# Experts behind the first five processed in an order made on the chip from their token counts

**Profiler page.** The page is one execution under the profiler, slowest core; times in us unless marked ns, Lnnn a source line. Parts: engine busy times, 40 slices in busy tenths (PEclk is TensorE's granted clock), DMA queues, the critical chain, the costliest instruction groups (busy, mean ns, idle before and its releaser), DMA issues.

```text
span 461.8 us, 7867 instructions
## 1 busy us (share of the span) xinstructions
PE 363.8 (79%) x1598; PEld 257.8 (56%) x1599; DVE 274.5 (59%) x694; ACT 237.3 (51%) x489; POOL 187.1 (41%) x172
## 2 busy tenths in 40 slices
PE   3960005689995999999989999999999999998600
PEld 2320003365443556665657888878888888876400
DVE  0898996599995641896453233356494976735100
ACT  2779838537425745760362433455685965825200
POOL 4050000073241065671775334667475444244241
PEclk9995555979997999996999999999999999999965
DMA  7930000040000273141339858888989789653551
GB/s 224 385 135 0 0 1 0 0 184 2 0 1 1 84 280 116 51 144 67 140 115 311 286 145 226 183 201 174 226 171 243 229 280 292 203 62 49 71 71 23
DMA packets 25054, 62.05 MB, mean 134 GB/s; under 512 B 5120, under 2 KB 6400, under 8 KB 22976
## 3 DMA queue, kind: packets, MB, share of 16 engines
q1 hardware_dynamic: 16288, 40.94, 25.5%
q0 software_dynamic: 8736, 20.77, 23.0%
HBM read 42.70 MB, written 19.01 MB: 134 GB/s over the span
## 4 chain that ended last, share of the span: by engine, by line
DMA 33%; PE 27%; DVE 14%; issue 11%; ACT 5%; POOL 4%; POOLq 2%; SPq 1%; DVEq 0%; ACTq 0%
DMA out<-y,row_i 14%; DMA out<-y_late,row_i 10%; PE ps_gu L908 6%; DMA out<-y,last_rows 4%; PE ps_s L856 4%; PE ps_y L926 3%; PE ps_s L840 3%; DVE ctx_sb L1130 3%; DMA xg<-z_dram,tok_i 3%; PE ps_m L869 2%; PE ps_s L854 2%; DMA out<-y_late,last_rows 2%; POOL out L494 1%; POOLq L485 1%; POOL xg L475 1%
## 5 line engine op out<-in xcount | busy, mean ns | idle before, releaser
L1305 DVE TENSOR_TENSOR w_low<-w_raw,w_high (+1 forms) x48 | 58.3, 1248 | 14.5 <-ACT w_high L687 13.6
L892 PE MATMUL ps_gu<-w_high,xh 128*128 x156 | 64.5, 414 | 0.5 <-DVE xl L1386 0.5
L894 PE MATMUL ps_gu<-w_high,xl 128*128 x156 | 61.1, 392 | 0.0
L893 PE MATMUL ps_gu<-w_low,xh 128*128 x156 | 60.9, 390 | 0.0
L475 POOL DMA_INDIRECT xg<-z_dram,tok_i x39 | 44.7, 1147 | 22.7 <-DVE hb L1394 13.4
L687 ACT ACTIVATE w_high<-w_raw (+1 forms) x48 | 48.6, 1051 | 10.4 <-issue 6.7
L1386 DVE TENSOR_TENSOR xl<-ps_s,xh 128x512 fp32r<-128x512 f32 x39 | 26.8, 688 | 44.0 <-ACT xh L710 38.3
L452 POOL TENSOR_TENSOR hb<-sg,upc 128x256 f32<-128x256 f32 x16 | 15.5, 966 | 64.8 <-ACT upc L667 64.8
L1394 DVE SCALAR_TENSOR_TENSOR hb<-ps_gu,xg,sg 128x256 f32<-128x256 f32 x39 | 18.9, 484 | 36.3 <-ACT sg L752 31.1
L447 POOL TENSOR_SCALAR z_sb<-x_sb,rstd,nb 128x512 f32<-128x512 f32 x16 | 14.1, 896 | 63.2 <-DVE nb L1258 58.7
L494 POOL DMA_INDIRECT out<-y_late,row_i x14 | 22.7, 1624 | 37.6 <-DMA out<-y,row_i 13.1
(11 more groups left out here) (233 smaller groups left out, 797.7 us busy)
## 6 DMA issues: line engine op xcount, KB each, us to landing
w_raw<-in_L_ffn_experts_gate_up SPq DMA_DIRECT2D x16, 1024.0 KB
w_raw<-in_L_ffn_experts_down SPq DMA_DIRECT2D x16, 512.0 KB
x_sb<-in_x SPq DMA_DIRECT2D x4, 1024.0 KB, 9.4
z_dram<-z_sb SPq DMA_DIRECT2D x16, 256.0 KB, 2.5
out<-x_sb SPq DMA_DIRECT2D x1, 2048.0 KB, 7.6
out<-x_sb SPq DMA_DIRECT2D x2, 1024.0 KB
xg<-z_dram,tok_i POOLq DMA_INDIRECT x39
w_sh<-in_L_ffn_shared_gate_w SPq DMA_DIRECT2D x1, 512.0 KB, 12.9
```

What stands on the lines that cost most here:

```text
L892: mm(bank, high[:, ks], w_of(w[0], k), start=(k == 0), stop=False)
L893: mm(bank, high[:, ks], w_of(w[1], k), start=False, stop=False)
L894: last = mm(bank, low[:, ks], w_of(w[0], k), start=False, stop=(k == n - 1))
L1305: v.tensor_tensor(low[:, cs], raw(e)[:, cs], high[:, cs].bitcast(f32), ALU.subtract).then_inc(wl_rd, 1)
```

**Timings so far.**

| what | value |
| --- | --- |
| median of three runs | 462.77 us (460.99 to 465.31) |
| profiled execution: its own time | 463.85 us |
| profiled execution: its span | 461.8 us |
| TensorE busy | 363.8 us, 79% |
| VectorE / ScalarE / GpSimd busy | 274.5 / 237.3 / 187.1 us |
| chain of waits, by engine | DMA 33%, TensorE 27%, VectorE 14%, issue 11% |
| TensorE busy from 260 to 400 us | 139.5 of 140 us, granted clock 1.00 |
| last weight load issued | 395.67 us |
| last matmul begins near | 437 us |

**Task.**

```python
scores = sigmoid(x @ gate_w)
_, selected = top_k(scores + expert_bias[None, :], 2)
top_scores = take_along_axis(scores, selected, axis=1)
top_scores = top_scores / (top_scores.sum(-1, keepdims=True) + 1e-20)
shared = silu(x @ shared_gate_w) * (x @ shared_up_w) @ shared_down_w
comb = zeros((T, E)).at[arange(T)[:, None], selected].add(top_scores)
for e in range(E):
    g, u = split(x @ experts_gate_up[e], 2, axis=-1)
    routed = routed + comb[:, e:e + 1] * (silu(g) * u @ experts_down[e])
return shared + routed
```

**Change tried.** The first five experts keep their places. The other eleven are ranked by token count on VectorE and put into places so that the rank r (0 is the greatest) goes to place max(2r - 11, 10 - 2r): many and few in turn, the greatest last. Tile counts, starts, the table of experts and the addresses of the weight loads follow the new places.

```diff
+ASIS = RING
+MOVED = E - ASIS
             def load_expert(e, done=None):
                 dst = raw(e)
+                if not isinstance(e, int) or e >= ASIS:
+                    e = sp.value_load(eid_i[0:1, bass.ds(e, 1)], min_val=0, max_val=E - 1)
...
             sp.wait_ge(o_st, 32)
+            sp.wait_ge(tab_rd, 4)
             for e in range(RING, LOADED):
...
-            sp.wait_ge(tab_rd, 4)
             with sp.Fori(LOADED, E) as e:
...
+            iota(place_no[:], [[1, MOVED]])
...
-                for c in range(3):
+                for c in range(4):
                     last = mm(ps_m[0:1, TE + c * 64:TE + c * 64 + TABLE], tab[:, c:c + 1], ident[:, 0:TABLE], start=True, stop=True)
...
+            def place_experts():
+                st.link(v.scalar_tensor_tensor(at_e[:], incl[:, ASIS:, T - 1], float(E), iota_e[:, ASIS:], ALU.mult, ALU.add))
+                st.link(v.tensor_tensor(here, at_e[:, :].unsqueeze(1).to_broadcast([P, MOVED, MOVED]),
+                                        at_e[:, :].unsqueeze(2).to_broadcast([P, MOVED, MOVED]), ALU.is_gt))
+                st.link(v.tensor_reduce(at_e[:], here, AX.X, ALU.add))
+                st.link(v.tensor_scalar(at_e[:], at_e[:], 2.0, -float(MOVED), ALU.mult, ALU.add))
+                st.mark(v.tensor_scalar(here_w[:, 0, :], at_e[:], -1.0, -1.0, ALU.mult, ALU.add))
+                st.mark(v.tensor_copy(ntp[:, 0:ASIS], ntl[:, 0:ASIS]))
+                st.done()
+                st.link(v.tensor_tensor(at_e[:], at_e[:], here_w[:, 0, :], ALU.max))
+                st.link(v.tensor_tensor(here, place_no[:, :].unsqueeze(2).to_broadcast([P, MOVED, MOVED]),
+                                        at_e[:, :].unsqueeze(1).to_broadcast([P, MOVED, MOVED]), ALU.is_equal))
+                st.link(v.tensor_tensor(here_w, here, ntl[:, ASIS:].unsqueeze(1).to_broadcast([P, MOVED, MOVED]), ALU.mult))
+                st.link(v.tensor_reduce(ntp[:, ASIS:], here_w, AX.X, ALU.add))
+                st.link(v.tensor_tensor_scan(tend[:], ones_e[:], ntp[:], 0.0, ALU.mult, ALU.add))
+                st.link(v.tensor_tensor(ntp[:], tend[:], ntp[:], ALU.subtract))
+                st.mark(v.tensor_copy(tst[:, 0:ASIS], ntp[:, 0:ASIS]))
+                st.mark(v.tensor_tensor(here_w, here.rearrange("p q e -> p e q"),
+                                        ntp[:, ASIS:].unsqueeze(1).to_broadcast([P, MOVED, MOVED]), ALU.mult))
+                st.done()
+                st.link(v.tensor_reduce(tst[:, ASIS:], here_w, AX.X, ALU.add))
...
             st.link(v.tensor_scalar(ntl[:], ntl[:], 1.0, None, ALU.max))
-            st.link(v.tensor_tensor_scan(tend[:], ones_e[:], ntl[:], 0.0, ALU.mult, ALU.add))
-            st.link(v.tensor_tensor(tst[:], tend[:], ntl[:], ALU.subtract))
+            place_experts()
...
+            st.mark(v.tensor_copy(eid[:, 0:ASIS], iota_e[:, 0:ASIS]))
+            st.mark(v.tensor_tensor(here_w, here, iota_e[:, ASIS:].unsqueeze(1).to_broadcast([P, MOVED, MOVED]), ALU.mult))
...
+            st.mark(v.tensor_reduce(eid[:, ASIS:], here_w, AX.X, ALU.add))
...
+            st.mark(v.tensor_copy(eid_i[:], eid[0:1, :]))
+            st.mark(v.scalar_tensor_tensor(junk_e[:, 3, :], iota_e[:], tab[:, 0:1], eid[:], ALU.is_equal, ALU.mult,
+                                           accum_out=tab[:, 3:4]))
...
             def gate(t, c):
-                e = d.value_load(te_i[0:1, bass.ds(t, 1)], min_val=0, max_val=E - 1)
+                e = d.value_load(share_i[0:1, bass.ds(t, 1)], min_val=0, max_val=E - 1)
```

More of the change, by code:

```diff
@@ L185, in build @@
         when = sb("when", [P, 2, E])
[L186 to L189, removed]
+        place_no = sb("place_no", [P, MOVED])
+        at_e = sb("at_e", [P, MOVED])
+        eid = sb("eid", [P, E])
+        eid_i = sb("eid_i", [1, E], i32)
+        ntp = sb("ntp", [P, E])
+        tab = sb("tab", [P, 6])
+        junk_e = sb("junk_e", [P, 4, E])
+        tables = sb("tables", [1, 4, TABLE], i32)
+        te_i, next_i, more_i, share_i = (tables[:, k, :] for k in range(4))
         groups_f = sb("groups_f", [1, 2])
@@ L257, in build @@
         cmp_f = r2[:, 2 * TE:3 * TE].rearrange("p (e j) -> p e j", e=E)
+        here, here_w = (r2[:, 3 * TE + 128 * k:3 * TE + 128 * k + MOVED * MOVED].rearrange("p (q e) -> p q e", e=MOVED) for k in range(2))
         ohB = [r3[:, k * T * P // 2:(k + 1) * T * P // 2].bitcast(bf16).rearrange("p (b t) -> p b t", t=T) for k in range(2)]
@@ L817, in _ @@
             mm(ps_m[:, 0:P], wq[:], wk[:], start=True, stop=True).then_inc(m_mm, 1)
-            pe.wait_ge(consts, 13)
+            pe.wait_ge(consts, 14)
             pe.wait_ge(ctx_ld, 16)
@@ L1115, in brackets @@
                 v.tensor_tensor(ln_b[:, hs], nmean[:, 0, hs], nt_[:, 0, hs], ALU.mult).then_inc(ln_rd, 1)
-            d.wait_ge(consts, 13)
+            d.wait_ge(consts, 14)
             def search(h):
@@ L1339, in _ @@
             st.mark(v.memset(when[:], -1.0))
+            st.mark(v.tensor_copy(eid[:, 0:ASIS], iota_e[:, 0:ASIS]))
+            st.mark(v.tensor_tensor(here_w, here, iota_e[:, ASIS:].unsqueeze(1).to_broadcast([P, MOVED, MOVED]), ALU.mult))
             st.mark(v.memset(free_f[:], 0.0))
-            st.mark(v.tensor_scalar(junk_e[:, 0, :], tend[:], part_id[:, 0:1], 0.0, ALU.is_le, ALU.add, accum_out=tab[:, 3:4]))
-            st.mark(v.tensor_scalar(junk_e[:, 1, :], tend[:], part_id[:, 0:1], 0.0, ALU.is_lt, ALU.add, accum_out=tab[:, 4:5]))
+            st.mark(v.tensor_scalar(junk_e[:, 0, :], tend[:], part_id[:, 0:1], 0.0, ALU.is_le, ALU.add, accum_out=tab[:, 4:5]))
+            st.mark(v.tensor_scalar(junk_e[:, 1, :], tend[:], part_id[:, 0:1], 0.0, ALU.is_lt, ALU.add, accum_out=tab[:, 5:6]))
             st.done()
+            st.mark(v.tensor_reduce(eid[:, ASIS:], here_w, AX.X, ALU.add))
             st.mark(v.tensor_scalar(when[:, 0, 3:], tend[:, 2:E - 1], -float(AHEAD), 0.0, ALU.add, ALU.max))
@@ L1346, in _ @@
             st.mark(v.tensor_copy(free_f[:, RING:], tend[0:1, 0:E - RING]))
-            st.mark(v.tensor_scalar(tab[:, 0:1], tab[:, 3:4], float(E - 1), None, ALU.min))
-            st.mark(v.tensor_tensor(tab[:, 4:5], tab[:, 3:4], tab[:, 4:5], ALU.is_gt))
+            st.mark(v.tensor_scalar(tab[:, 0:1], tab[:, 4:5], float(E - 1), None, ALU.min))
+            st.mark(v.tensor_tensor(tab[:, 5:6], tab[:, 4:5], tab[:, 5:6], ALU.is_gt))
             st.mark(v.tensor_scalar(groups_f[:, 0:1], tend[0:1, E - 1:E], float(GROUP - 1 - FIRST - LAST), None, ALU.add))
@@ L1352, in _ @@
             st.mark(v.tensor_tensor(when[:, 0, :], when[:, 0, :], when[:, 1, :], ALU.max))
-            st.mark(v.scalar_tensor_tensor(tab[:, 4:5], tab[:, 3:4], E - 0.5, tab[:, 4:5], ALU.is_gt, ALU.max))
+            st.mark(v.scalar_tensor_tensor(tab[:, 5:6], tab[:, 4:5], E - 0.5, tab[:, 5:6], ALU.is_gt, ALU.max))
             st.mark(v.tensor_copy(free_i[:], free_f[:]))
+            st.mark(v.tensor_copy(eid_i[:], eid[0:1, :]))
+            st.mark(v.scalar_tensor_tensor(junk_e[:, 3, :], iota_e[:], tab[:, 0:1], eid[:], ALU.is_equal, ALU.mult,
+                                           accum_out=tab[:, 3:4]))
             st.mark(v.tensor_copy(groups_i[:], groups_f[:]))
@@ L1358, in _ @@
                                            accum_out=tab[:, 1:2]))
-            st.mark(v.tensor_scalar(tab[:, 2:3], tab[:, 4:5], 16.0, None, ALU.mult))
+            st.mark(v.tensor_scalar(tab[:, 2:3], tab[:, 5:6], 16.0, None, ALU.mult))
             st.done()
@@ L1371, in _ @@
             v.tensor_tensor(row_i[:], slot_f[:, 0, :], slot_f[:, 1, :], ALU.add).then_inc(row_rd, 1)
-            v.tensor_copy(tables[:], ps_m[0:1, TE:TE + 192].rearrange("p (c s) -> p c s", c=3)[:, :, 0:TABLE]).then_inc(tab_rd, 3)
+            v.tensor_copy(tables[:], ps_m[0:1, TE:TE + 256].rearrange("p (c s) -> p c s", c=4)[:, :, 0:TABLE]).then_inc(tab_rd, 3)
             split_low(0)
```

**Effect.** New time over old: 1.0169, so slower.

The kernel with the change takes 475.0 us (median of ten runs, 468.43 to 480.16), the kernel before 465.3 us in the same ten rounds (460.99 to 467.3). The ratio is 1.0169, with a 95% interval of 1.0109 to 1.0229: 7.9 us slower. Single runs of one kernel spread by up to 12 us here, and a ratio leaves out runs more than 1.5% above their kernel's fastest, so all that follows goes by ratios with their intervals, and by traces.

What follows compares the result with a forecast made beforehand. Behind tile 21, gapless TensorE (about 4.8 us a tile) and the chain of scatters waiting on landings were held to run neck and neck; 3.5 - 7.75 + 3.0 + 1.5 = +0.2 us, no change: 462.5 us, between 455 and 469.

Steps and rivals of the forecast that it cites:

- Eleven small operations of 0.3 us each delay all by 3.5 us: On VectorE ahead of the inversion that TensorE waits for: eleven linked operations are added, moving everything behind by 3.5 us.
- The later additions to the tables hide behind the inversion: Operations added to the tables later were to run behind the inversion's matmuls on TensorE; no time was counted for them.
- win 7.75 us: In the chain of scatters: a run of three tiles no longer meets the weight loads, minus 7.75 us.
- lose 3.0 us and 1.5 us: Beside the weight loads: a fourth single-tile expert comes among them, plus 3.0 us, and half of a pair, plus 1.5 us.
- 17.61 us: Time a run of three tiles holds the scatter chain beside the weight loads; 9.86 us after them.
- 8.59 us: Time a single tile's scatter holds the chain beside the weight loads, read from 395.05 to 403.64.
- the 5.63 us for a single after the loads: Time a single tile's scatter holds the chain once the loads are over, read from 434.84 to 440.47.
- splits that hold ScalarE: Splits of short runs, due up to two tiles earlier, find weights not landed: some 6 us unhidden, ending near 469 us.
- A run of three at the end wins little: At the end, three tiles last instead of one win little by themselves, since the same waits stand ahead in the chain.

**Why the prediction was wrong.**

The change made the kernel slower by 7.9 us (ratio 1.0169), where no change was forecast. Two losses of like size did it. The first is the chain of small operations that makes the order on VectorE: with the chain kept and the experts left in the order of their numbers the kernel took 4.7 us more than before (ratio 1.0101, 1.0038 to 1.0164), and TensorE idles 5.49 us ahead of the inversion where it idled 1.15 us in two waits. The second is the new order itself: with the order given from the start and no chain the kernel took 5.4 us more (1.0116, 1.0046 to 1.0186). Its likely start is a held split: ScalarE, about to split one expert's weights into a high and a low part, stands until a buffer comes free. With one pair and one single tile exchanged in that order, so that the hold goes, the kernel took 7.3 us less than before (0.9843, 0.978 to 0.9906). The two parts add to more than the whole, 10.1 us beside 7.9 us, within their intervals. What the order adds on top of the chain, 3.2 us by the ratios, is not clear of the noise: the profiled executions of the changed kernel and of the chain alone have nearly the same span (471.3 and 471.5 us), while their medians are 475.0 and 471.5 us. So in the changed kernel itself the chain, 4.7 of the 7.9 us, is the part that is clear.

Point by point:

- *Eleven small operations of 0.3 us each delay all by 3.5 us.* The way was right, the size was short (and eleven of 0.3 us are 3.3 us). Operations over 121 elements took 0.28 to 0.36 us, near the estimate from 0.41 us for 256. But three over 5 to 11 elements took 1.15 to 1.22 us, each until an instruction of GpSimd ended, where two others of that size took 0.16 and 0.17 us. VectorE's chain grew by 6.85 us, some 3.1 us of it in these three; 2.1 us came back later, and TensorE lost 4.3 us at this place. An estimate by elements has no term for an engine that blocks another.
- *The later additions to the tables hide behind the inversion.* They did: VectorE still waits 4.25 us for it before it reads its result, 3.21 us before.
- *The runs that meet the weight loads win 7.75 us, lose 3.0 us and 1.5 us, so the order gives 3.3 us.* This sum missed, even in its sign: the order alone lost 5.4 us. From tile 21, the first of the moved experts, to the last scatter the new order did win, 2.5 us beside the same kernel in the old order. That this lies near 3.3 us is in part luck: the run of three beside the loads held the chain for 15.9 us in that old order, not 17.61 us, and the first three singles beside them for 9.1 to 10.1 us in the new one, not 8.59 us. One of the readings was not a landing, either: the 5.63 us for a single after the loads ended with ScalarE's copy, and a single whose landing ended the wait held the next for 5.30 us in the same trace. What failed was to let the sum begin at tile 21: from tile 18 to tile 21 the new order lost 8.1 us (22.3 us for 14.2 us), a term that the sum left at nothing.
- *That loss seems to begin at a held split.* The weights' high parts go through five buffers, so the split for a place in the order needs the expert five places ahead to be done. The table puts it three tiles ahead of its use, and no earlier than one tile behind that expert; with four one-tile experts between, both fall on tile 22, and ScalarE, which works in program order, gets there before the down product of expert 4's last tile. It stands 3.3 us in the changed kernel and 3.5 us with the order given, and its gating for the next tile, the gather and the scatter behind it on GpSimd all start late. In the old order the four experts between never hold fewer than five tiles at such a place. The prediction named splits that hold ScalarE as the strongest way to lose, at 469 us, but for weights that had not landed; it was a buffer that had not come free, and it did not work out from the program which split that would be.
- *A run of three at the end wins little.* With only the last two experts of the old order swapped the kernel took 0.9972 (0.9935 to 1.0009) of the time before. That was right.

That the hold starts the loss is likely and not shown by itself. The exchange that takes it away also breaks up the row of four one-tile experts. With the split put one tile later and the row kept, the kernel with the order given came to 0.9864 (0.9792 to 0.9937), from four runs between 457.84 and 467.68 us whose median was 464.57 us beside 466.02 us; in the changed kernel the same step left 6.2 us of loss (1.0132, 1.0081 to 1.0182), as TensorE then waited 3.4 us for the split's low part.

How a hold of 3.5 us becomes a loss of 5 us and more is known in part. In the new order given, the scatters behind it go out about 9.5 us apart, nearly together with the weight loads, about 10 us apart; with the pair and the single exchanged, they are 8 us and 8.5 us apart. Late scatters reach TensorE through the four output buffers: from 390 to 420 us ScalarE waits 15.3 us for scatters to land in the new order and 8.6 us in the old one, and TensorE idles 8.9 us from 340 to 420 us where it idles 1.5 us. Right behind the hold TensorE idles 1.86 us, and its granted clock is 0.50 from 362.0 to 364.5 us, the lower of its two levels (1.2 GHz); over 360 to 380 us it is 0.91, and 1.00 with the old order given. With each scatter in rows of its own, without waits between experts, the new order stood only 1.8 us behind an old one, with wide intervals. So the waits between scatters seem to enlarge the loss; why loads and scatters slow each other more in that beat was not tried.

**What to carry to other kernels.**

An order made from data can cost twice: by the chain that makes it, wherever an engine waits for it, and by every rule in the program that counted on the old order, here a ring of buffers with tables of when to split. Before choosing an order, put it through those rules place by place, with the actual counts: without the chain, the exchange of two neighbours moved the kernel from 1.2% slower than before to 1.6% faster. And small linked operations on VectorE are to be priced with what GpSimd does at that moment, not by their elements alone: three took 1.15 to 1.22 us here where two others of their size took 0.16 and 0.17 us.

**What was not expected of the hardware.**

- In the chain on VectorE an operation over 11 elements took 0.17 us at 194.11 and another 1.22 us at 195.25, the second ending with GpSimd's instruction. In the kernel before, two products over 256 elements took 2.83 us together beside GpSimd, after the change 0.76 us with GpSimd idle.
- A lone scatter of one tile holds the next for 5.3 to 5.7 us once the loads are over, and for 8 to 10 us beside them; a run of three beside them held it for 17.6 us in the kernel before, 15.9 us with the same order given by copies and 13.5 us with the last two experts swapped. One row of one trace is a thin base for such a price.
